# One decoder kernel: layer 1's pairs in a row, or the next pair's projections, norms and first scores placed among the experts of the current one

## The chip, the cores and the metric

The kernel runs on one core of a Trainium2 chip. Its engines are TensorE (PE in the rows; its weight loads are PEld), VectorE (DVE), ScalarE (ACT), GpSimd (POOL) and the sync engine (SP, which here only issues DMAs). The metric is the device time of one execution in microseconds (us); lower is better.

## The reference

Eight sequences of 256 tokens with 256 features go through two decoder layers. The change concerns only the second, layer 1. Per sequence it computes:

```
x = x + attention(layernorm(x))       # 16 heads of 16, rotated q and k, decayed causal scores,
                                      # softmax, only the top 13 of each row are kept
x = x + depool(rmsnorm(layernorm(x)) @ W_in.T + b_in, rmsnorm(ctx))   # scan over ctx, gathered back
x = x + moe(layernorm(x))             # gates from the mean row (top 2 of 8), 8 experts 256 -> 256
                                      # with gelu, all computed, weighted by the gates
```

Layer 0 before it ends with a routed expert block, so that the first thing that layer 1 does with a sequence is to gather its two expert rows per token and add them, weighted, to x.

## The kernel before

The program is written engine by engine: in `layer1` each engine has its own function, and the order of the instructions on an engine is the order in which that function calls them. Everything between engines is a semaphore wait. The eight sequences are worked on in four pairs; b = (i, h) is sequence h (0 or 1) of pair i, B[0] and B[1] are the two of the current pair, `after` the two of the next. Each h has four PSUM banks, `bank[h][0..3]`. A DVE, ACT or PE instruction on the heads works on a group of four heads; with two sequences and four groups a pair has eight rows of attention work, `steps`, numbered here row 0 to row 7, the two sequences taking turns.

The steps of one pair in their order:
- **The head.** PE turns the normed rows (`turn_rows`, L190), projects q and k (L1728, 512 columns), ACT copies them out, DVE rotates them (L1953 to L1957), PE turns them per group (L1737), ACT copies that (`qkT`), PE makes the first scores (L1709, L1717) and the values (L1745).
- **The rows.** For each row DVE finds the eight largest (L1969), takes them out (L1973), finds the next eight (L1979) and keeps what reaches the 13th (L1986), with ACT's exponentials (L1633) in between. PE turns the kept weights (L1812), makes the next scores of this sequence, multiplies by the values (L1765, `weighted`) and turns the heads back (L1774). Patch states (L1784, L1796) go between.
- **The tail.** `attention_rows` (L1993, L1995) divides, PE turns and projects out (L1834), DVE adds (L2002) and makes statistics, POOL the power of -1/2 (L1547), DVE norms (L182), PE turns (L190), projects in (L1847), and the same again for the norm before the experts.
- **The experts.** Eight experts for each sequence on PE (L1860), Gelu on ACT (L1680), accumulation on DVE (L2072), the gates beside them (L1869, L1675, L2027 to L2039). In between DVE adds the gathered rows of the next pair (`combine`, L1934) and makes its first norm. Then PE turns the sum back (L1877) and DVE writes y.

POOL gathers the rows of the next pair at the start of a pair (L1537), marks the patch places (`pick`, L1558), and adds the depooled rows (L1563, L1571). In front of the four pairs stands an opening for pair 0: gather, combine, norm.

The loads of layer 1's constants (`layer1_loads`) are issued by the sync engine in layer 0, after the first pair of it. The wait for them is a DVE wait in the expert block of layer 0.

## Time and profile before

| | us |
|---|---|
| median of 3 runs | 1115.0 (1113.77 to 1122.06) |
| the profiled execution, its own time | 1117.69 |
| span of the profiled execution | 1115.9 |
| mean granted TensorE clock in it | 0.908 |
| PE, DVE, ACT, POOL busy | 909.7, 757.8, 465.6, 196.3 |

The span runs from the first to the last instruction; 1.8 us lie around it. The busy times are sums over the whole program, of which layer 0 takes the first half and layer 1 the time from about 580 us on. No engine is busy throughout layer 1, so what limits it has to be read stage by stage. A granted clock of 1.00 is TensorE's full 2.4 GHz, 0.50 is 1.2 GHz; a number between them means that a stretch had some of each.

### The profile page before, as it was taken

Reading aid. Unit: us, or ns where it says so; the run is one execution under the profiler, and the core shown is the slowest. Engines: PE = TensorE matmul, PEld = TensorE weight load, DVE = VectorE, ACT = ScalarE, POOL = GpSimd, SP = SyncE. Lnnn points to the kernel's source line nnn. Section 1 sums busy time; section 2 is a strip of 40 time slices with the busy share of each in tenths; the row PEclk is TensorE's granted clock in tenths of the full one; section 3 lists DMA queues with packets and bytes.
Section 4 is the critical chain, followed back from the end, with each engine's and each line's share of the span. In section 5 each row is a group of like instructions: output and inputs, shape, how many; then the busy total and the mean of one; then the engine's idle time right before and its main releaser. Section 6 shows DMA issues by size and latency. Waiting matters only on the chain. (4 is left out here: it accounts for less than half of the span.)

```text
span 1115.9 us, 21559 instructions
## 1 busy us (share of the span) xinstructions
PE 909.7 (82%) x8056; PEld 704.8 (63%) x8056; DVE 757.8 (68%) x2889; ACT 465.6 (42%) x1270; POOL 196.3 (18%) x262
## 2 busy tenths in 40 slices
PE   7979989988977519999955786987789786998788
PEld 5857767766754407677643665865567565766567
DVE  3587686688678503423426996789957997679954
ACT  3053243334325113223302663656645664556635
POOL 3202140131131131001012301130020401120020
PEclk9999978999986759999987898998999888997999
DMA  7340010030000055356310100010000100000000
GB/s 275 112 166 20 24 44 20 1 123 21 1 8 7 1 149 167 125 185 216 109 38 24 40 3 1 1 58 2 2 1 20 40 3 1 1 20 2 2 1 19
DMA packets 42312, 57.32 MB, mean 51 GB/s; under 512 B 7202, under 2 KB 35409, under 8 KB 41952
## 3 DMA queue, kind: packets, MB, share of 16 engines
q1 hardware_dynamic: 35584, 40.01, 11.1%
q0 software_dynamic: 5248, 14.69, 4.0%
q10 hardware_dynamic: 1376, 1.25, 0.4%
q8 instruction: 63, 1.03, 0.4%
q14 instruction: 41, 0.34, 0.1%
HBM read 45.97 MB, written 11.53 MB: 52 GB/s over the span
## 5 line engine op out<-in xcount | busy, mean ns | idle before, releaser
L1860 PE MATMUL bank<-xnT_b,l_expert_w 128*128 128x256 f32 x512 | 114.7, 381 | 3.7 <-ACT xnT_b L1596 3.7
L1860 PEld LDWEIGHTS bank<-xnT_b,l_expert_w 128*128 128x128 f32 x512 | 95.8, 190 | 16.9 <-ACT xnT_b L1596 4.7
L1812 PE MATMUL bank<-identf,kept 128*128 128x128 f32 x384 | 69.7, 330 | 30.8 <-DVE kept L1986 30.6
L576 ACT ACTIVATE probs<-bank,nmax 128x256 f32<-128x256 f32 x128 | 59.6, 474 | 80.5 <-DVE nmax L1039 80.5
L1633 ACT ACTIVATE exps<-bank,nmax_b 128x256 f32<-128x256 f32 (+7 forms) x256 | 76.1, 384 | 32.9 <-DVE shared L1973 32.8
L1812 PEld LDWEIGHTS bank<-identf,kept 128*128 128x128 f32 x384 | 53.1, 169 | 45.0 <-DVE kept L1986 44.4
L1302 PE MATMUL bank<-rowsT,w 128*128 128x320 f32 x256 | 75.5, 456 | 0.0
L1986 DVE SCALAR_TENSOR_TENSOR kept<-bank,top,exps 128x256 f32<-128x256 f32 (+7 forms) x256 | 72.9, 348 | 2.8 <-ACT exps L1633 2.8
L1973 DVE MATCH_REPLACE8 shared<-top,bank 128x256 f32<-128x256 f32 (+7 forms) x256 | 73.7, 292 | 0.0
L1266 ACT ACTIVATE hid<-bank,b 128x320 f32<-128x320 f32 x64 | 33.7, 527 | 95.1 <-PE bank L1302 95.1
L1596 ACT ACTIVATE shared<-bank 128x512 f32<-128x512 f32 x96 | 56.4, 597 | 40.4 <-PE bank L1812 39.7
L1302 PEld LDWEIGHTS bank<-rowsT,w 128*128 128x128 f32 x256 | 50.7, 201 | 21.5 <-issue 3.3
L1969 DVE MAX8 top<-bank 128x8 f32<-128x256 f32 (+7 forms) x256 | 57.7, 290 | 1.2 <-issue 1.2
L434 POOL TENSOR_TENSOR rstd<-var,mhalf 128x2 f32<-128x2 f32 x24 | 17.5, 728 | 223.0 <-DVE var L174 220.3
L1979 DVE MAX8 top<-shared 128x8 f32<-128x256 f32 (+7 forms) x256 | 56.3, 284 | 0.0
L1312 PE MATMUL bank<-w,hid 128*128 128x256 f32 x256 | 55.9, 379 | 0.0
L1312 PEld LDWEIGHTS bank<-w,hid 128*128 128x128 f32 x256 | 48.6, 190 | 7.1
L1380 DVE TENSOR_TENSOR outr<-bank,b 128x256 f32<-128x256 f32 x16 | 6.8, 424 | 67.6 <-PE bank L1312 67.6
L793 PE MATMUL bank<-identf,probs 128*128 128x128 f32 x256 | 43.3, 318 | 10.1 <-DVE probs L1048 9.6
L793 PEld LDWEIGHTS bank<-identf,probs 128*128 128x128 f32 x256 | 34.6, 164 | 21.8 <-DVE probs L1048 14.7
L1680 ACT ACTIVATE hid_b<-bank,l_expert_b 128x256 f32<-128x256 f32 x96 | 38.6, 478 | 22.7 <-PE bank L1860 22.6
L1036 DVE TENSOR_REDUCE smax<-bank 128x2 f32<-128x512 f32 x64 | 43.8, 684 | 5.8 <-PE bank L783 5.6
(243 smaller groups left out, 1976.9 us busy)
## 6 DMA issues: line engine op xcount, KB each, us to landing
w<-in_L_ffn_w SPq DMA_DIRECT2D x16, 1024.0 KB, 8.1
src<-in_ctxT SPq DMA_DIRECT2D x8, 512.0 KB, 3.4
patch<-in_ctx POOLq DMA_DIRECT2D x8, 512.0 KB, 5.3
slots<-zeros POOLq DMA_DIRECT2D x8, 320.0 KB, 9.0
l_expert_w<-in_L_ffn_expert_wT SPq DMA_DIRECT2D x1, 2048.0 KB, 10.0
rows<-slots SPq DMA_DIRECT2D x8, 256.0 KB, 5.3
expert_rows<-outr SPq DMA_DIRECT2D x8, 256.0 KB, 2.3
y_dram<-y SPq DMA_DIRECT2D x8, 256.0 KB, 2.2
```

What stands on the lines that cost most here:

```text
L576: act.activation(probs[h][:, j, :], bank[h][j // 2][:, (j % 2) * S:(j % 2 + 1) * S], ACT.Exp, bias=nmax[h][:, ch, j:j + 1], scale=XD ** -0 ...
L793: last = pe.transpose(bank[h][j // 2][:, ((j % 2) * TB + s) * P:((j % 2) * TB + s + 1) * P], probs[h][:, j, s * P:(s + 1) * P], identf[:, :])
L1302: last = pe.matmul(bank[h][j % 4][:, 0:CAP], w1[h][:, c, j * P:(j + 1) * P], rowsT[h][:, c, :], start=(c == 0), stop=(c == DT - 1))
L1312: last = pe.matmul(bank[h][t][0:n, 0:D], hid[h][:, j, s0:s0 + n], w2[h][:, j, :], start=(j == 0), stop=(j == FT - 1))
L1596: act.activation(out, psum, ACT.Copy, **kw).then_inc(done, 1)
L1633: last = act.activation(exps[h][:, o:o + n], bank[h][q][:, o % 512:o % 512 + n], ACT.Exp, bias=nmax[h][:, k:k + 1], scale=RD ** -0.5)
L1812: last = pe.transpose(bank[h][q][:, n * P:(n + 1) * P], kept[h][:, o:o + P], identf[:, :])
L1860: last = pe.matmul(bank[h][e % 3][:, o * S:(o + 1) * S], g["expert_w"][:, k, e * D + o * P:e * D + (o + 1) * P], xnT[h][:, k * S:(k + 1) * ...
L1969: dve.max(top1[h][:, k, :], bank[h][o // 512][:, o % 512:o % 512 + n]).then_inc(top1_r.sems[h], 1)
L1973: dve.match_replace(rest[h][:, o:o + n], top1[h][:, k, :], bank[h][o // 512][:, o % 512:o % 512 + n], -3.0e38).then_inc(rest_r.sems[h], 1)
L1979: dve.max(top2[h][:, k, :], rest[h][:, o:o + n]).then_inc(top2_r.sems[h], 1)
L1986: dve.scalar_tensor_tensor(kept[h][:, to:to + n], bank[h][o // 512][:, o % 512:o % 512 + n], top2[h][:, k, TOPK - 9:TOPK - 8], exps[h][:, ...
```

## The change

Only `layer1` changes. Layer 0 and the block of its experts are the same, the issue of `layer1_loads` on the sync engine among them: it stands in the same place in both programs.

- The head is taken out of a pair. Pair i+1's four q and k projections, its values, its rotation, its turned heads and its first scores are issued during pair i: q and k of token tile 0 behind rows 5 and 6, q and k of tile 1 and the values in the tail, the rotation in the tail and among the experts, the eight groups of turned heads one after each of eight experts, the first scores behind experts 11 and 15. On DVE the first row of pair i+1 (all but the keeping) goes among the experts too. All of it uses bank 3 of each sequence. A new tile `nextT` holds the turned rows, and the rotation's scratch (`turned`) now lies in `exps`.
- The gather, the combination and the first norm run two pairs ahead (`later`). The combination moves from DVE (four instructions for a sequence) to POOL (six: four products, two sums), except for pair 0. The opening therefore does pair 1 as well: its gather, its combination on POOL, its norm on DVE, its turned rows on PE.
- `attention_rows` of B[0] stands inside row 7 instead of behind it, and its out-projection before the turned kept weights of row 7. `weighted` and `heads_back` follow each row at once.
- Of B[1], the norm and the in-projection move into the first experts of B[0], and experts 3 and 4 of B[0] come before expert 0 of B[1].
- Semaphores count up through the whole layer; the waits and clears at the end of a pair (`finish`) and the small instructions that only stood beside a wait (`idle`, `idle_v`) are gone.

```
         def _(pe):
...
+            def body(i, has_after, has_later):
+                B, after, later = pairs(i)
+                steps = [(b, gr) for gr in range(NG) for b in B]
+                for n, (b, gr) in enumerate(steps):
+                    if n == len(steps) - 1:
+                        if has_after:
+                            pe.wait_ge(*av_r(B[0]))
+                            queries_keys(after[0], 1, 3)
+                        turn_heads(B[0])
+                        out_projection(B[0])
+                    turn_kept(b, gr)
+                    if 1 <= n < len(steps) - 1:
...
+                        if done == 2 and has_after:
+                            pe.wait_ge(*av_r(c, 3))
+                            queries_keys(after[c[1]], 0, 3)
                     if gr < NG - 1:
                         scores(b, gr + 1)
+                    weighted(b, gr)
+                    heads_back(b, gr)
+                if has_after:
+                    pe.wait_ge(*qk_r(after[0]))
+                    values(after[0])
+                turn_normed(N5, B[0], 2)
                 turn_heads(B[1])
+                in_projection(B[0])
                 out_projection(B[1])
+                if has_after:
+                    pe.wait_ge(*av_r(B[1]))
+                    queries_keys(after[1], 1, 3)
                 turn_normed(N6, B[0], 0)
+                if has_after:
+                    pe.wait_ge(*qk_r(after[1]))
+                    values(after[1])
+                for n, (e, h) in enumerate(EXPERTS):
...
+                    for k in range(2):
+                        if has_after and QKT_AT[k] <= n < QKT_AT[k] + NG:
...
+                            turn_heads_in(after[k], gr, 3)
+                        if has_later and n == LATER_AT[k]:
+                            pe.wait_ge(*qkT_r(after[k]))
+                            turn_rows(later[k], 3)
...
         def _(pool):
...
+            def combine(b):
...
+                pool.wait_ge(*got_in(b))
+                for t in range(TB):
+                    for k in range(2):
+                        pool.tensor_tensor(got[h][:, 2 * t + k, :], got[h][:, 2 * t + k, :], wts[h][:, t, k:k + 1].broadcast_to([P, D]),
+                                           ALU.mult).then_inc(scaled.sem, 1)
+                pool.wait_ge(*scaled((i - 1, h)))
+                both = got[h][:, :, :].rearrange("p (t k) d -> p t k d", k=2)
+                pool.tensor_tensor(x, x, both[:, :, 0, :], ALU.add).then_inc(comb.sem, 1)
+                pool.wait_ge(*comb((i - 1, h), 1))
+                pool.tensor_tensor(x, x, both[:, :, 1, :], ALU.add).then_inc(comb.sem, 1)
```

The order of the instructions at the places that matter. First the opening on DVE. Here `got` are the gathered rows, `xn_b` the normed rows, `turned` the scratch of the rotation, `top` the first maxima of row 0. Before, from the last combination on:

```order
L182 TENSOR_SCALAR xn_b<-x_all,mv_b,rstd_b 128x256 x4
L97 ISA x4
L1953 TENSOR_TENSOR turned<-qk,l_rope_sin 128x256 x2
L1954 TENSOR_TENSOR shared<-qk,l_rope_cos 128x32x16
L1957 TENSOR_TENSOR shared<-shared,turned 128x32x16
```

And after, from the fourth rotation to the first maxima:

```order
L2088 TENSOR_TENSOR exps<-qk,l_rope_sin 128x256 x2
L2089 TENSOR_TENSOR shared<-qk,l_rope_cos 128x32x16
L2092 TENSOR_TENSOR shared<-shared,exps 128x32x16
L168 BN_STATS stats_b<-x_all 128x6 x2
L172 BN_AGGR mv_b<-stats_b 128x2 x2
L174 TENSOR_SCALAR var_b<-mv_b 128x2
L168 BN_STATS stats_b<-x_all 128x6 x2
L172 BN_AGGR mv_b<-stats_b 128x2 x2
L174 TENSOR_SCALAR var_b<-mv_b 128x2
L182 TENSOR_SCALAR xn_b<-x_all,mv_b,rstd_b 128x256 x4
L2099 MAX top<-bank 128x8 x8
```

The statistics and the norm of pair 1 now stand between the last rotation and the first maxima of pair 0, and they wait for POOL's combination of pair 1.

Second, PE at the end of a pair's experts and the head behind them, before; the first digit of a bank is the sequence h, the second the bank's number:

```order
L1860 MATMUL bank10<-xnT_b1,l1_expert_w 128x256 x4
L190 MATMUL bank00<-identf,xn_b0 128x128 x4
L1860 MATMUL bank11<-xnT_b1,l1_expert_w 128x256 x4
L1877 MATMUL bank03<-identf,turned0 128x128 x4
L190 MATMUL bank10<-identf,xn_b1 128x128 x4
L1877 MATMUL bank13<-identf,turned1 128x128 x4
L1728 MATMUL bank02<-l1_qkv_w,xnT_b0 128x512 x2
L1728 MATMUL bank03<-l1_qkv_w,xnT_b0 128x512 x2
L1728 MATMUL bank12<-l1_qkv_w,xnT_b1 128x512 x2
L1728 MATMUL bank13<-l1_qkv_w,xnT_b1 128x512 x2
L1737 MATMUL bank00<-identf,shared0 128x128 x4
```

And after, PE from B[1]'s norm (`xn_b1`) to the fourth group of turned heads (`shared0`) of the next pair, in the middle of the experts:

```order
L190 MATMUL bank10<-identf,xn_b1 128x128 x4
L1898 MATMUL bank10<-xnT_b1,l1_expert_w 128x256 x4
L1907 MATMUL bank13<-l1_gate_w,pooledb1 128x8 x2
L1804 MATMUL bank03<-identf,shared0 128x128 x4
L1898 MATMUL bank02<-xnT_b0,l1_expert_w 128x256 x4
L1804 MATMUL bank03<-identf,shared0 128x128 x4
L1898 MATMUL bank11<-xnT_b1,l1_expert_w 128x256 x4
L1804 MATMUL bank03<-identf,shared0 128x128 x4
L1898 MATMUL bank00<-xnT_b0,l1_expert_w 128x256 x4
L1804 MATMUL bank03<-identf,shared0 128x128 x4
```

The turned heads moved from behind the experts to between them, one group after each expert, all through one bank, so that each group waits for ACT's copy of the one before.

Third, PE in the tail, from the last `weighted` of a pair to its first expert, after:

```order
L1951 MATMUL bank13<-identf,attT1 128x128 x2
L1793 MATMUL bank03<-l1_qkv_w,nextT0 128x256 x4
L190 MATMUL bank02<-identf,xn_b0 128x128 x4
L190 MATMUL bank10<-identf,xn_b1 128x128 x4
L1885 MATMUL bank01<-l1_win_w,xnT_b0 128x256 x4
L1872 MATMUL bank11<-l1_attn_out_w,attT1 128x256 x4
L1784 MATMUL bank13<-l1_qkv_w,nextT1 128x512 x2
L190 MATMUL bank00<-identf,xn_b0 128x128 x4
L1793 MATMUL bank13<-l1_qkv_w,nextT1 128x256 x4
L1898 MATMUL bank00<-xnT_b0,l1_expert_w 128x256 x4
```

Between the steps of B[0]'s chain (L190, L1885, L190, L1898) there now stand the values of the next pair (L1793), its q and k (L1784) and B[1]'s out-projection (L1872); before, this place held B[0]'s and B[1]'s norms and in-projections and nothing else.

## Rows read from the trace of the kernel before

**Rows 1.** Windows: length, PE, PEld, DVE, ACT, POOL busy (instructions), granted clock, DMA.

```profile
594.20:612.31 18.11, 14.05 (x113) 8.43 (x114) 11.98 (x37) 5.66 (x12) 1.71 (x3) 0.78 0.01 1
669.23:797.96 128.73, 105.99 (x1308) 83.21 (x1308) 106.57 (x452) 71.56 (x181) 22.84 (x26) 0.93 0.05 14
797.96:925.67 127.71, 105.26 (x1308) 82.79 (x1308) 106.56 (x452) 71.35 (x181) 22.82 (x26) 0.93 0.05 14
925.67:1053.78 128.11, 106.62 (x1308) 84.20 (x1308) 106.02 (x448) 71.38 (x181) 14.61 (x16) 0.92 0.02 6
1053.78:1115.90 62.12, 47.98 (x342) 40.05 (x342) 36.12 (x115) 28.70 (x70) 5.64 (x8) 0.96 0.03 9
```

**Rows 2.** Windows inside pair 1: some of its rows, its tail, experts and head.

```profile
757.00:765.00 8.00, 6.91 (x127) 5.76 (x128) 8.00 (x43) 4.74 (x13) 0.00 (x0) 0.64 0.01 2
...
802.90:825.10 22.20, 16.26 (x150) 12.33 (x150) 14.32 (x47) 7.28 (x21) 4.96 (x7) 0.92 0.00 1
825.10:854.80 29.70, 29.70 (x146) 26.25 (x147) 20.70 (x58) 17.23 (x39) 3.09 (x3) 1.00 0.00 1
854.80:868.95 14.15, 12.59 (x118) 7.56 (x117) 10.62 (x25) 6.39 (x14) 0.39 (x2) 1.00 0.11 38
```

**Rows 3.** DVE in order of time: the opening's norm, the first maxima, a negated maximum.

```profile
597.48 0.73 DVE L182 TENSOR_SCALAR xn_b<-x_all,mv_b,rstd_b 128x256 f32<-128x256 f32 x2 [0.27 <-POOL rstd_b L1547]
...
612.31 1.81 DVE L1969 MAX8 top<-bank 128x8 f32<-128x256 f32 x8
...
751.88 0.80 DVE L1976 TENSOR_SCALAR nmax_b<-top 128x8 f32<-128x8 f32 x1
```

**Rows 4.** Groups by line on POOL in pair 1: busy, mean ns, idle before.

```profile
L1537 POOL DMA_INDIRECT got<-expert_rows,rows_i x9 | 9.3, 1037 | 3.0 <-issue 3.0
...
L1571 POOL TENSOR_TENSOR x_all<-x_all,depool_all 128x512 f32<-128x512 f32 x2 | 2.5, 1268 | 0.0
```

**Rows 5.** POOL products of the combination's form: least, median, most ns, first and last start.

```profile
L468 POOL TENSOR_TENSOR xv<-vb,mask_col x16: 608/618/992, 41.2 to 323.5; 128x256 f32<-128x256 f32 x16
```

**Rows 6.** DVE in order of time, row 7 of pair 1 (start, length, instruction, [idle, releaser]).

```profile
797.96 0.42 DVE L1969 MAX8 top<-bank 128x8 f32<-128x256 f32 x1
...
802.01 1.76 DVE L1979 MAX8 top<-shared 128x8 f32<-128x256 f32 x8
803.70 2.26 DVE L1986 SCALAR_TENSOR_TENSOR kept<-bank,top,exps 128x256 f32<-128x256 f32 x8
...
811.14 0.35 DVE L1993 RECIPROCAL attr<-att 128x32 f32<-128x32 f32 x1 [3.13 <-ACT att L1596]
```

**Rows 7.** PE in order of time, tail, experts and head of pair 1.

```profile
808.98 0.87 PE L1765 MATMUL bank<-shared,vals 128*32 128x128 f32 x40 [0.26 <-ACT shared L1596]
...
810.84 1.99 PE L1834 MATMUL bank<-l_attn_out_w,attT 128*128 128x256 f32 x8
...
817.98 1.99 PE L1847 MATMUL bank<-l_win_w,xnT_b 128*128 128x256 f32 x8 [0.93 <-ACT xnT_b L1596]
...
825.10 1.99 PE L1860 MATMUL bank<-xnT_b,l_expert_w 128*128 128x256 f32 x8 [0.93 <-ACT xnT_b L1596]
...
833.36 19.24 PE L1860 MATMUL bank<-xnT_b,l_expert_w 128*128 128x256 f32 x88
...
857.18 7.11 PE L1728 MATMUL bank<-l_qkv_w,xnT_b 128*128 128x512 f32 x16
864.12 1.91 PE L1737 MATMUL bank<-identf,shared 128*128 128x128 f32 x16
...
867.23 1.30 PE L1717 MATMUL bank<-qkT 16*32 16x256 f32 x64
```

**Rows 8.** ACT in order of time, the second gate of pair 1.

```profile
834.40 1.28 ACT L1675 ACT_TABLE_LOAD   x1
```

**Rows 9.** Page groups of ACT: busy, mean ns of one, idle before, releaser.

```profile
L1596 ACT ACTIVATE shared<-bank 128x512 f32<-128x512 f32 x96 | 56.4, 597 | 40.4 <-PE bank L1812 39.7
...
L1680 ACT ACTIVATE hid_b<-bank,l_expert_b 128x256 f32<-128x256 f32 x96 | 38.6, 478 | 22.7 <-PE bank L1860 22.6
```

More of the change, by code:

```diff
@@ L1587, in _ @@
+            for i in range(PAIRS):
+                body(i, i < PAIRS - 2)
         @block.scalar
@@ new lines, in exponentials, with kept_turned, states_out @@
+                last.then_inc(exp_r.sems[h], 1)
+            def kept_turned(b, gr):
+                h = b[1]
+                for q in range(3):
+                    out = keptT3[h][:, 0, :, :] if q == 2 else keptT3[h][:, 1:3, 1 - q, :]
+                    copy(out, bank[h][q][:, :].rearrange("p (a n) -> p a n", a=2), kT_r.sems[h], kT_psum(b, 3 * gr + q + 1))
+            def states_out(b):
+                h = b[1]
+                copy(state[h][:, :, :].rearrange("p t n -> p (t n)"), bank[h][3][:, :], st_r.sem, st_psum(b))
@@ new lines, in expert @@
+            def expert(b, e):
+                h = b[1]
+                if e == 0:
+                    pe.wait_ge(*N6["xts"](b))
+                if e >= 3:
+                    pe.wait_ge(*e_r(b, e - 2))
+                for o in range(DT):
+                    for k in range(DT):
+                        last = pe.matmul(bank[h][e % 3][:, o * S:(o + 1) * S], g["expert_w"][:, k, e * D + o * P:e * D + (o + 1) * P],
+                                         xnT[h][:, k * S:(k + 1) * S], start=(k == 0), stop=(k == DT - 1))
+                last.then_inc(e_psum.sems[h], 1)
```

1013 lines of the change are left out of this document (555 added, 458 removed).

## The prediction


> **What bounds the kernel now.** I read the windows first, cut where a pair's row 7 begins, since the same moment exists in both programs (layer 0, half of the span, is left alone by the change): three intervals of 128.73, 127.71 and 128.11 us, and 62.12 us from the last row 7 to the end [rows 1]. In such an interval PE works 106 us and DVE 106.5, so neither is full; the time is set stage by stage. The windows inside pair 1 show it [rows 2]. Among the rows DVE is busy 8.00 of 8.00 us: it is the bound there, at any clock. The tail takes 22.20 us with PE busy 16.26 and DVE 14.32: a chain between engines. The experts take 29.70 us with PE busy 29.70 at clock 1.00: PE is the bound. The head takes 14.15 us, in which DVE's rotation and PE's projections wait for each other.
>
> So the change can win at most the head and some of the tail's idle time, it cannot shorten the rows, and whatever PE gets among the experts makes that stretch longer.
>
> **The opening: +9.2 us.** DVE reaches the first maxima at 612.31 today [rows 3]. After the change it must first have pair 1's statistics and norm. POOL's power for pair 0 is over at about 597.5 (the norm that waits for it starts at 597.48 [rows 3]). Four small copies ahead of it add 0.3. Eight gathers of 1.04 us with 0.3 between them are 10.4 us with a start of 0.5 [rows 4]: 608.7. A sequence's combination is four products of 0.62 [rows 5] and two sums of 1.27 [rows 4], 5.0 us; two are 10.0. DVE's rotations run until about 612 beside the first, for which I add 0.8: 619.5. Then statistics 1.1, power 0.7, norm 0.7: 622.1, which is 9.8 later than 612.31. Rows 0 to 6 at 7.94 us each plus 0.7 for POOL beside them give 678.4 for row 7, against 669.23 today, where the first row waits for its scores and exponentials: +9.2. No other engine has work that could use this gap.
>
> **A row.** Row 7 of pair 1 starts at 797.96; the second maxima start 4.05 later, the keeping 5.74 later and ends at 8.0 [rows 6]. First maxima take 1.73 of the 4.05, taking out 2.32, the second maxima 1.69, keeping 2.2 before the next row starts: 7.94 from row to row. The change moves none of the rows off DVE, and PE's and ACT's orders in them still leave slack, also at half clock.
>
> **One interval, from row 7 (time 0) to row 7 of the next pair.** The links are read from the old tail: `weighted` starts 1.86 before the out-projection, with ACT, PE and ACT between [rows 7]; from the in-projection over sum, statistics, power, norm, turn and copy to the first expert 7.12, the same again from the out-projection to the in-projection (817.98 less 810.84) [rows 7]. PE prices: eight matmuls of 256 columns about 1.8, experts 1.735 each (88 matmuls, 11 experts, 19.1 us), q and k of one tile 1.72 (four of them in 6.94), a group of heads turned 0.45 (16 in 1.9), scores 1.5 [rows 7].
> - *Row 7.* PE first does q and k of B[1]'s successor, 0.5 to 2.2, then `weighted` of row 6; ACT gives B[0]'s last heads at 4.8. `attention_rows`, now inside the row, wants them at 4.05: 0.75 of waiting and 1.05 of work, so row 7 ends at 9.8, not 8.0.
> - *Tail.* B[0]'s out-projection ends at 9.6. Row 7's turned weights and `weighted` follow until 12.8, heads back at 14.1; POOL and DVE give B[0]'s norm at 13.3. PE's order then is: values to 15.8, two turns to 16.7, in-projection 17.7 to 19.5 (it waits for ACT, which has copied the values first), B[1]'s out-projection to 21.3, q and k to 23.0, turn to 23.7, values (after a copy) to 25.65. The first expert starts at 25.65; today at 27.14 (825.10 less 797.96). So the tail has taken in 8.8 us of PE's head work (three tiles of q and k in this stretch, two of values) and is 1.5 shorter.
> - *Experts.* Sixteen experts are 27.8 us, gates 0.8, two norm turns and B[1]'s in-projection 2.7, eight groups of heads 3.6, two turned rows 0.9, first scores of one sequence 1.5, one turn back 0.45: 37.6. Two waits come on top. Expert 0 of B[1] waits for B[1]'s norm: 1.15. The second group of heads waits for ACT, which stands behind the gate of B[1] (DVE rotates for 2.0 us ahead of it) and a table load of 1.28 [rows 8]: 2.65. Together 41.4: the last expert ends at 67.05. Today it is 29.70.
> - *Handing over.* Gelu, accumulation, turning back, y: 4.15, to 71.2. Row 0 has had its maxima among the experts.
> - *Rows.* First maxima of row 1 1.73, keeping of row 0 2.3, copies 0.3, the rest of row 1 6.2, rows 2 to 6 five times 7.94: 50.3, to 121.5.
>
> To this I add 0.6 in the two intervals in which POOL combines beside the rows: the negated maximum took 0.80 us for eight elements beside POOL's L1558 [rows 3], and one or two of them per pair will meet a product or a sum. Another 0.5 is for half clock: windows among the rows stand at 0.64 [rows 2]. That gives 122.6 twice. The third has no `later`: 120.8. Against 128.73, 127.71 and 128.11 [rows 1] these are -6.1, -5.1 and -7.3, together **-18.5**. What is late next in each interval is PE among the experts.
>
> A rule of the Trainium skill speaks against moving the combination: by its page "SBUF — State Buffer", section "Who interferes with whom", a DVE instruction with two SBUF inputs contends with a GpSimd instruction that reads SBUF, one of them waiting for the whole of the other. The rotation has two such inputs, so by that rule POOL would stand still from 608.7 to 612, 3.3 us in place of my 0.8, and the time would be 2.5 us more. The slow negated maximum above agrees with the page's kind of wait; the rotation beside a GpSimd sum is in no row here.
>
> **The end: -2.0 us.** The last pair has no head work. Row 7 ends at 9.05 (`attention_rows` inside, no wait), B[0]'s chain reaches the first expert at 21.3 instead of 27.1, the experts with B[1]'s norm, in-projection and one wait of 1.1 end at 54.0, and 5.7 us of Gelu, sum and store follow: 59.7. With 0.4 for the clock that is 60.1 against 62.12 [rows 1].
>
> **Costed at nothing:** the loads of layer 1's constants, which are issued at the same place in both programs, whatever the short description says of them; `finish`, whose waits lie where DVE waits for the projections anyway; the memsets of 0.06 us; y and its store, off the path but for the last.
>
> **Sum:** 9.2 - 18.5 - 2.0 = -11.3 us. The profiled execution took 1117.7 with what lies around its span, so 1106.4 for an execution like it. That execution is 2.7 above the median of the runs; from the median, 1115.0, I get 1104. A measurement here can tell about 1%, 11 us, from no change.
>
> **The rivals.**
> - *Fewer waits than counted.* My two waits among the experts (3.8 us an interval) and the one in row 7 rest on ACT's and DVE's order and may come out shorter; the hand-over too. PE's 106 us of work [rows 1] leave room. At 2.5 us less an interval: -8, 1096. For it: PE runs without a gap for 29.70 us today. Against it: every group of heads uses one bank. Chance 0.22.
> - *Longer chains.* The tail is now a line of some fifteen hand-overs between PE, ACT, DVE and POOL with head work in front of each. Half a us more in four of them is 2 us a pair, +8: 1112, within 1% of before. With the full blocking on POOL above it is 1114. Chance 0.25.
> - *The clock.* Slower than before. PE's stretch from row 7 to the last expert, 67 us, is now on the path nearly throughout, and each us of PE work done at 1.2 GHz costs another. Today the experts run at 1.00, but windows with little PE work are followed by 0.64 [rows 2], and the new waits lie among the experts. It turns the gain into a loss from 11.3/4 = 2.8 us of such work per pair beyond mine; at 6 us it is +24: 1128. Against it: the stretch is denser than the old tail. Chance 0.08.
> - *The pipeline is not one.* If the second group of heads and those behind it waited for Gelu each time, a slot would be 1.735 + 0.2 + 0.9 for two Gelus + 0.6 for the copy [rows 9] + 0.45 = 3.9 instead of 2.2 us, for eight slots 14 us an interval, and the head would be back: 1104 + 3 x 14 = 1146. ACT has about 0.5 us of slack per slot in my order and is never behind for long. Chance 0.03.
>
> **How the numbers follow.** The forecast, 1100 to 1108, has 0.42; the rivals 0.22, 0.25, 0.08 and 0.03. The range leaves out the last two and the outer parts of the first two: 1093 to 1117. Faster by over 1%, below 1103.9: nearly all of the first rival (0.22) and a good half of the forecast's case (0.25), 0.47. Slower by over 1%: 0.08. The rest 0.45.
>
> **What would show it.** In the changed kernel's profile: the first maxima of pair 0 near 622, with DVE idle for some 6 us before it, waiting for POOL; intervals from row 7 to row 7 of 121 to 123; an expert stretch of about 41 us in which PE has one wait of one and one of two to three us near its sixth expert; the head gone. I am wrong if rows take longer than 7.94 us (then POOL or PE disturbs DVE), if the expert stretch is not near 41, or if the opening costs much less or more than nine.

## The result and the profile after

The changed kernel took 1109.97 us in the median of 20 executions (1105.5 to 1115.81), the kernel before 1118.71 (1111.07 to 1122.06) in 20 beside it: ratio 0.9938, 95% interval [0.9919, 0.9957], which is 5 to 9 us less. I had forecast 1104, 11.3 us less. Run again with the first experiments it gave 0.9904 [0.9872, 0.9937], 9.9 us less. So there is a gain of 0.6 to 1%; it was forecast too large, and from a median of three runs that lay 3.7 us below that of twenty.

The profiled execution took 1113.51 with a span of 1110.7, against 1117.69 and 1115.9. The windows of the changed kernel, cut as in [rows 1]: from layer 1's first copy to the first maxima of pair 0, the three intervals from row 7 to row 7, and the end (length, then PE, PEld, DVE, ACT and POOL busy, granted clock, DMA share, GB/s).

```profile
584.89:629.00 44.11, 21.43 (x220) 14.32 (x220) 29.12 (x69) 9.78 (x23) 32.26 (x35) 0.75 0.17 49
684.96:806.91 121.95, 104.04 (x1308) 84.38 (x1308) 103.67 (x435) 70.50 (x181) 32.34 (x34) 0.92 0.05 15
806.91:926.72 119.81, 101.97 (x1308) 82.89 (x1308) 103.11 (x432) 70.51 (x181) 15.07 (x14) 0.93 0.02 6
926.72:1046.02 119.30, 99.68 (x1294) 81.89 (x1295) 99.79 (x417) 68.54 (x175) 13.09 (x12) 0.92 0.02 6
1046.02:1110.70 64.68, 50.23 (x304) 41.87 (x302) 35.83 (x114) 28.45 (x69) 5.62 (x6) 0.90 0.03 9
```

Against 128.73, 127.71 and 128.11 in [rows 1] the intervals are 6.8, 7.9 and 8.8 us shorter, together 23.5. The end is 2.6 longer, at a clock of 0.90 in place of 0.96. The first window has its counterpart in the kernel before, 32.94 us; the changed opening is 11.2 longer.

```profile
579.37:612.31 32.94, 14.05 (x113) 8.43 (x114) 21.19 (x57) 5.89 (x13) 10.36 (x14) 0.65 0.11 33
```

That window starts at 579.37, the new one at 584.89. These 5.5 us are layer 0, whose code is the same. To learn what they are worth I profiled the kernel before once more (below): in the two profiles its layer 1 repeats to 0.03 us a stretch, and only its start moves. So I compare layer 1 alone, from its first copy to the end of the span: 536.5 us before, 525.8 after (529.8 in a second profile of the changed kernel, below).

**The opening after.** DVE in order of time (start, length, instruction, [idle before it, releaser]): the third and fourth rotation, the second sequence's statistics, the first maxima.

```profile
612.71 1.22 DVE L2088 TENSOR_TENSOR exps<-qk,l_rope_sin 128x256 f32<-128x256 f32 x2
...
615.90 1.59 DVE L2088 TENSOR_TENSOR exps<-qk,l_rope_sin 128x256 f32<-128x256 f32 x2
617.41 1.76 DVE L2089 TENSOR_TENSOR shared<-qk,l_rope_cos 128x512 f32<-128x512 f32 x1
619.20 1.63 DVE L2092 TENSOR_TENSOR shared<-shared,exps 128x512 f32<-128x512 f32 x1
...
625.75 0.75 DVE L168 BATCH_NORM_STATS2 stats_b<-x_all 128x6 f32<-128x256 f32 x2 [3.84 <-POOL x_all L1543]
...
629.00 1.81 DVE L2099 MAX8 top<-bank 128x8 f32<-128x256 f32 x8
```

And POOL beside it: the first of its gathers, then the two combinations.

```profile
603.36 1.07 POOL L1524 DMA_INDIRECT got<-expert_rows,rows_i  x1 [0.17 <-issue]
...
613.70 3.50 POOL L1537 TENSOR_TENSOR got<-got,wts 128x256 f32<-128x256 f32 x4
617.28 1.34 POOL L1541 TENSOR_TENSOR x_all<-x_all,got 128x512 f32<-128x512 f32 x1
618.69 1.59 POOL L1543 TENSOR_TENSOR x_all<-x_all,got 128x512 f32<-128x512 f32 x1
620.25 2.77 POOL L1537 TENSOR_TENSOR got<-got,wts 128x256 f32<-128x256 f32 x4
```

The chain is the forecast one, with two waits of DVE for POOL (3.84 us and, for the power, 0.33). The gathers take 10.3 us, as worked out. But side by side both engines slow down: a rotation, 2.0 us alone, takes 3.2 and 4.9, and POOL's first combination 6.55 (613.70 to 620.25) where the forecast had 5.0.

**An interval after.** PE in order of time in pair 0: the first expert, then the place where the turned heads of the next pair (L1804) stand between the experts.

```profile
709.82 1.89 PE L1898 MATMUL bank<-xnT_b,l_expert_w 128*128 128x256 f32 x8
...
725.21 1.89 PE L1898 MATMUL bank<-xnT_b,l_expert_w 128*128 128x256 f32 x8
729.16 0.66 PE L1804 MATMUL bank<-identf,shared 128*128 128x128 f32 x4 [2.06 <-ACT qkT L1611]
729.66 3.25 PE L1898 MATMUL bank<-xnT_b,l_expert_w 128*128 128x256 f32 x8
732.70 0.97 PE L1804 MATMUL bank<-identf,shared 128*128 128x128 f32 x4
733.50 1.89 PE L1898 MATMUL bank<-xnT_b,l_expert_w 128*128 128x256 f32 x8
```

The first expert starts 24.86 us behind row 7 (forecast 25.65; 27.14 before). The wait of two to three microseconds is where it was forecast, 2.06. Behind it PE is at half clock for one expert and one group of heads (729.66 to 733.50, granted clock 0.56), 3.8 us in place of 2.2. In pair 1 of the same execution it is not:

```profile
851.12 0.66 PE L1804 MATMUL bank<-identf,shared 128*128 128x128 f32 x4 [2.06 <-ACT qkT L1611]
851.61 1.89 PE L1898 MATMUL bank<-xnT_b,l_expert_w 128*128 128x256 f32 x8
```

**The end after.** PE in the last pair's tail and at its first expert; the rows of the kernel before are in [rows 7].

```profile
1051.57 1.11 PE L190 MATMUL bank<-identf,xn_b 128*128 128x128 f32 x4 [1.55 <-DVE xn_b L2134]
1053.37 3.78 PE L1872 MATMUL bank<-l_attn_out_w,attT 128*128 128x256 f32 x8 [0.69 <-ACT attT L1611]
...
1068.82 0.66 PE L190 MATMUL bank<-identf,xn_b 128*128 128x128 f32 x4 [1.82 <-DVE xn_b L182]
1070.40 2.87 PE L1898 MATMUL bank<-xnT_b,l_expert_w 128*128 128x256 f32 x8 [0.93 <-ACT xnT_b L1611]
```

The out-projection takes 3.78 us, 1.99 in [rows 7]: it is on the path, at a granted clock of 0.50, which is 1.2 GHz. The first expert, 24.4 us behind row 7 (forecast 21.3), is partly at half clock too (0.67 in its 2.87 us). In the last pair no q, k and values of a next pair stand in the tail, and PE waits there.

### The profile page after: what moved, and what is told of

It reads as the page before. It is cut to its first block and busy times, and to the rows that moved or that the text cites. A ratio compares the mean times of both kernels' runs of the same rounds, so it can differ in the third digit from the quotient of the medians.

```text
span 1110.7 us, 21450 instructions
## 1 busy us (share of the span) xinstructions
PE 906.4 (82%) x8056; PEld 711.9 (64%) x8056; DVE 752.9 (68%) x2833; ACT 462.6 (42%) x1270; POOL 226.7 (20%) x282
## 5 line engine op out<-in xcount | busy, mean ns | idle before, releaser
L1898 PE MATMUL bank<-xnT_b,l_expert_w 128*128 128x256 f32 x512 | 121.0, 386 | 4.6 <-ACT xnT_b L1611 4.6
L1898 PEld LDWEIGHTS bank<-xnT_b,l_expert_w 128*128 128x128 f32 x512 | 95.8, 193 | 17.6 <-ACT xnT_b L1611 5.8
L1838 PE MATMUL bank<-identf,kept 128*128 128x128 f32 x384 | 65.9, 325 | 28.5 <-DVE kept L2125 28.5
L1838 PEld LDWEIGHTS bank<-identf,kept 128*128 128x128 f32 x384 | 53.4, 168 | 38.6 <-DVE kept L2125 37.8
L1302 PEld LDWEIGHTS bank<-rowsT,w 128*128 128x128 f32 x256 | 50.3, 200 | 21.3 <-issue 3.0
L1695 ACT ACTIVATE hid_b<-bank,l_expert_b 128x256 f32<-128x256 f32 x96 | 39.8, 472 | 33.8 <-PE bank L1898 33.7
L1548 POOL TENSOR_TENSOR rstd_b<-var_b,mhalf_b 128x2 f32<-128x2 f32 x24 | 18.3, 763 | 171.0 <-DVE var_b L174 171.0
L793 PE MATMUL bank<-identf,probs 128*128 128x128 f32 x256 | 43.1, 317 | 10.8 <-DVE probs L1048 10.5
## 6 DMA issues: line engine op xcount, KB each, us to landing
l_expert_w<-in_L_ffn_expert_wT SPq DMA_DIRECT2D x1, 2048.0 KB, 11.2
```

The lines of the kernel that those rows point to most:

```text
L793: last = pe.transpose(bank[h][j // 2][:, ((j % 2) * TB + s) * P:((j % 2) * TB + s + 1) * P], probs[h][:, j, s * P:(s + 1) * P], identf[:, :])
L1302: last = pe.matmul(bank[h][j % 4][:, 0:CAP], w1[h][:, c, j * P:(j + 1) * P], rowsT[h][:, c, :], start=(c == 0), stop=(c == DT - 1))
L1838: last = pe.transpose(bank[h][q][:, n * P:(n + 1) * P], kept[h][:, o:o + P], identf[:, :])
L1898: last = pe.matmul(bank[h][e % 3][:, o * S:(o + 1) * S], g["expert_w"][:, k, e * D + o * P:e * D + (o + 1) * P], xnT[h][:, k * S:(k + 1) * ...
```

## The experiments

The three theories: the opening is late through POOL (gathers behind the power of pair 0, then the combinations beside the rotations); the intervals vary with half clock behind PE's wait of 2.06 us; the end is long because half clock falls on its path. Layer 1 by stretches, each from one profiled execution (us; "opening" runs to row 7 of pair 0, "sum" from the first copy to the end of the span):

| kernel | opening | interval 1 | 2 | 3 | end | sum | ratio of times |
|---|---|---|---|---|---|---|---|
| before | 89.86 | 128.73 | 127.71 | 128.11 | 62.12 | 536.5 | |
| before again | 89.89 | 128.72 | 127.68 | 128.10 | 62.11 | 536.5 | 1.0009 |
| changed | 100.07 | 121.95 | 119.81 | 119.30 | 64.68 | 525.8 | 0.9938 |
| changed again | 100.38 | 121.95 | 122.48 | 119.30 | 65.73 | 529.8 | 0.9904 |
| opening on DVE | 95.78 | 120.33 | 119.80 | 119.31 | 64.68 | 519.9 | 0.9874 |
| early gather | 94.08 | 122.00 | 119.82 | 119.32 | 65.38 | 520.6 | 0.9857 |
| POOL waits | 101.72 | 121.86 | 121.51 | 119.31 | 65.66 | 530.1 | 0.9932 |
| gates first | 103.35 | 119.61 | 119.16 | 119.11 | 64.05 | 525.3 | 0.9870 |
| gap filled | 100.36 | 120.29 | 121.54 | 119.33 | 63.07 | 524.6 | 0.9874 |
| work in the last pair | 100.36 | 121.96 | 122.48 | 119.30 | 63.14 | 527.2 | 0.9900 |
| all three | 93.87 | 119.66 | 119.17 | 118.69 | 63.49 | 514.9 | 0.9840 |
| all, trimmed | 93.60 | 121.34 | 119.16 | 119.75 | 61.48 | 515.3 | 0.9847 |
| two parts | 93.87 | 119.64 | 119.16 | 118.67 | 63.15 | 514.5 | 0.9785 |
| all, gap filled | 93.51 | 121.31 | 119.17 | 119.75 | 62.52 | 516.3 | 0.9802 |

No experiment puts the head back behind the experts by itself. What the move of the head is worth is therefore read from the intervals of the two kernels; the experiments test what stands in the way of more.

**The changed kernel again.**

> The changed kernel once more, nothing edited. In its first profile layer 1 began 5.5 us later than in the profile of before, though nothing ahead of layer 1 was changed. If that is the spread of single executions, a new profile shows another start of layer 1 (the first copies of the gather's row numbers were at 584.9 us; before had 579.4), while the distance from there to the first maxima stays 44.2 us and the intervals from row 7 to row 7 stay 121.9, 119.8 and 119.3 us within 0.5. If it belongs to the changed program, the start stays within a microsecond of 584.9. The ratio to before is expected at 0.992 to 0.996.

1109.04 us (1101.99 to 1111.47), 0.9904 [0.9872, 0.9937]. The first copy stands at 579.86: the 5.5 us of layer 0 were of that one execution. The intervals were expected to repeat within 0.5 us; the second is 122.48 in place of 119.81. It has half clock behind PE's wait of 2.06 us, as the first has, and a clock of 0.90 in the first 10 us of its row 7, which puts all that follows 1.0 us later. In the end the clock is 0.50 over the first 10 us:

```profile
1043.97:1053.97 10.00, 6.64 (x59) 4.89 (x58) 8.65 (x43) 5.22 (x14) 0.00 (x0) 0.50 0.01 2
```

**The kernel before again.**

> The kernel before, unchanged, with a profile of its own: how far its stretches vary from one execution to the next. If layer 0's clock varies with the execution alone, its first copy of layer 1 lies anywhere from 575 to 586 us, as in the five profiles of the changed kinds, and the distance from there to the first maxima of pair 0 (32.9 us), to row 7 of pair 0 (89.9) and the intervals (128.73, 127.71, 128.11) and the end (62.12) repeat to 0.5 us each except where clock windows differ. Time 1118, ratio 1.00.

1117.96 us, 1.0009 [0.9982, 1.0036]; first copy at 574.50. Three of its windows, which repeat those of [rows 1]:

```profile
574.50:607.46 32.96, 14.01 (x113) 8.39 (x114) 21.20 (x56) 5.89 (x13) 10.35 (x14) 0.65 0.12 33
...
664.39:793.11 128.72, 105.97 (x1308) 83.17 (x1308) 106.60 (x452) 71.45 (x181) 22.81 (x26) 0.93 0.05 14
...
1048.89:1111.00 62.11, 48.00 (x342) 40.10 (x342) 36.15 (x115) 28.67 (x70) 5.63 (x8) 0.96 0.03 9
```

In the fourteen profiles the first copy lies between 574.5 (a kernel before) and 584.9 (a changed one), the other twelve at 575 to 583, the first profile of before (579.4) among them: no difference in the start can be laid to the loads of the constants.

**Pair 1's combination in the opening on DVE**, behind the rotations. This cut and that of the early gather leave out the semaphore counts that follow from them.

```diff
 (pool)  for h in range(2):
-            combine((1, h))
-        for h in range(2):
             power(N4, (1, h))
 (dve)   for h in range(2):
             for t in range(TB):
                 rope((0, h), t)
         for h in range(2):
+            combine((1, h))
+        for h in range(2):
             first_stats((1, h))
```

> One part of the change undone: pair 1's combination in the opening is made by DVE (as pair 0's is), not by POOL. Theory of the port: DVE's third and fourth rotation took 3.2 and 4.9 us instead of 2.0 because POOL's products and sums ran beside them, and POOL's combination of the first sequence 6.5 us instead of 5.0. Then all four rotations take 2.0 us each here and the first maxima come 38.6 us after layer 1's first copies instead of 44.2, and the kernel gains 5 to 6 us. Rival: the rotations are late because ACT's copies of q and k are late; then they stay as long as they were and the gain is at most the 2 us by which DVE combines faster than POOL.

1103.86 us, 0.9874 [0.9842, 0.9906], 5.2 below the changed kernel beside it. Rotations are back at 2.0 us, and the combination of both sequences is one row on DVE:

```profile
610.74 3.25 DVE L2069 SCALAR_TENSOR_TENSOR x_all<-got,wts,x_all 128x256 f32<-128x256 f32 x8
```

The first maxima come 39.8 us behind the first copy, 44.4 in the changed kernel beside it; 38.6 had been expected. Moving this combination to POOL cost 4.6 us in the opening: 12 us on POOL stand for 3.3 on DVE, which was idle.

**POOL waits for the rotations**, so that nothing overlaps.

```diff
+            pool.wait_ge(*rope_r((0, 1)))
             for h in range(2):
                 combine((1, h))
```

> The changed kernel, but in the opening POOL's combination of pair 1 waits until DVE has finished the last rotation of pair 0, so the two no longer run side by side. Contention costs more than the overlap wins (the long blocking of my second estimate): rotations back to 2.0 us each and over at about 612 to 613, the two combinations 5.0 us each, first maxima no later than in the changed kernel (44.1 to 44.4 us behind the first copy) or earlier. Overlap wins more: the combinations start 2 to 3 us later than today and last 10.0 us against 12.0 today (from 609.0 to 621.0), so the first maxima come 1 to 2 us later, 45 to 46 us behind the first copy. Time 1109 to 1111 by either: what tells them apart is the trace.

1110.37 us, 0.9932 [0.9908, 0.9957]. POOL undisturbed, products and two sums:

```profile
607.78 2.32 POOL L1537 TENSOR_TENSOR got<-got,wts 128x256 f32<-128x256 f32 x4 [3.20 <-DVE shared L2093]
610.19 1.28 POOL L1541 TENSOR_TENSOR x_all<-x_all,got 128x512 f32<-128x512 f32 x1
611.54 1.27 POOL L1543 TENSOR_TENSOR x_all<-x_all,got 128x512 f32<-128x512 f32 x1
612.78 2.33 POOL L1537 TENSOR_TENSOR got<-got,wts 128x256 f32<-128x256 f32 x4
```

A combination is the 5.0 us of my sum. The first maxima come 45.7 us behind the first copy, 1.3 and 1.6 later than in the two profiles with the overlap: so the overlap pays, but contention takes 2.0 us of it (12.05 for two combinations against 10.0), where I had put 0.8.

**Pair 1 gathered early**, its row numbers and weights into tiles of their own, its rows into `hid`, and combined on DVE, one sequence on either side of the rotations.

```diff
 (pool)  for h in range(2):
             gather((0, h))
+        gather((1, 0))
         for h in range(2):
             power(N4, (0, h))
+        gather((1, 1))
-        for h in range(2):
-            gather((1, h))
-        for h in range(2):
-            combine((1, h))
 (dve)
+        combine((1, 0))
+        first_stats((1, 0))
         for h in range(2):
             for t in range(TB):
                 rope((0, h), t)
-        for h in range(2):
-            first_stats((1, h))
+        combine((1, 1))
+        first_stats((1, 1))
```

> The changed kernel with another opening: pair 1's rows are gathered right behind pair 0's (its first sequence ahead of the power of pair 0), into tiles of their own, and are combined on DVE, the first sequence ahead of the rotations and the second behind them. My theory says that the opening is late because pair 1's combination waits for eight gathers that stand behind pair 0's power, and is then worked through on POOL beside DVE's rotations: with both gone, from the first copy of layer 1 to the first maxima of pair 0 about 36 us (changed kernel 44.1 and 44.4, combination on DVE alone 39.8, before 32.9), and 3 to 4 us less in the time than with the combination on DVE alone, about 1100. The rival, that the gathers cost the same wherever they stand because pair 0's power and norm are then pushed back behind them on POOL: 39 to 40 us, and the time of the kernel with the combination on DVE. The intervals from row 7 to row 7 stay at 119.3 to 122.5 by both.

1101.66 us, 0.9857 [0.9825, 0.9889]. First maxima at 37.4 us (36 expected), row 7 at 94.1 (95.8 with the combination on DVE alone): 1.7 us less there, half of what was expected. The first maxima are 2.5 earlier, but the third row then comes 0.7 later, since the keeping of row 0 now waits for ACT's exponentials:

```profile
623.03 2.39 DVE L2133 SCALAR_TENSOR_TENSOR kept<-bank,top,exps 128x256 f32<-128x256 f32 x8 [0.52 <-ACT exps L1658]
```

**B[1]'s gates ahead of the rotation** that kept ACT from copying the first group of heads.

```diff
                     if n == 3:
+                        gate_tops(B[1])
                         if has_after:
                             rope(after[1], 0)
-                        gate_tops(B[1])
```

> Two DVE steps change places among the experts: the gate of the second sequence comes before the rotation of the next pair's tile, not behind it. PE waited 2.1 us there for ACT's copy of turned heads, with ACT behind the gate's exponential and its table load. Theory that this wait is on the path: it falls below 0.5 us and each of the three intervals is 1.5 to 2 us shorter, 4 to 6 us in all. Rival: what PE loses there DVE or the next wait takes back; the intervals stay within 0.5 us.

1104.84 us, 0.9870 [0.9839, 0.9901], 4.2 below the changed kernel beside it. PE's wait is 1.40, not below 0.5 as expected, and what follows is at full clock, in all three intervals:

```profile
727.01 0.66 PE L1804 MATMUL bank<-identf,shared 128*128 128x128 f32 x4 [1.40 <-ACT qkT L1611]
727.50 1.89 PE L1898 MATMUL bank<-xnT_b,l_expert_w 128*128 128x256 f32 x8
```

The first two intervals are 2.3 and 3.3 us shorter than in the changed kernel beside it. The shorter wait explains 0.7 of each, half clock behind the wait 1.6 to 1.7 (the table has both intervals without it, 120.33 and 119.80, with the wait unchanged), and the half clock in row 7 the last 1.0 of the second, which the exchange does not touch. The third interval, where no half clock was, is only 0.2 shorter: neither the 1.5 to 2 us for each nor the rival's half of one came about. The 4.2 us are the difference of two medians of six whose intervals overlap.

In the opening, which this edit leaves alone, the same contention as above fell another way: POOL ran the products of its first combination undisturbed and DVE stood.

```profile
608.67 4.31 DVE L2088 TENSOR_TENSOR exps<-qk,l_rope_sin 128x256 f32<-128x256 f32 x2
```

```profile
608.95 2.33 POOL L1537 TENSOR_TENSOR got<-got,wts 128x256 f32<-128x256 f32 x4
611.36 1.34 POOL L1541 TENSOR_TENSOR x_all<-x_all,got 128x512 f32<-128x512 f32 x1
```

The Trainium skill, page "SBUF — State Buffer", section "Who interferes with whom", says that of a DVE instruction with two SBUF inputs and a GpSimd instruction that reads SBUF one waits for the whole of the other, by the order of issue. These rows agree in that POOL lost nothing while DVE waited. But the two DVE instructions, 0.76 us alone, took 3.55 us more, which is longer than any two of POOL's instructions here: DVE waited for several in a row.

The first maxima still come 44.16 us behind the first copy, as in the changed kernel. What is later is row 7, at 103.35 us, 3 more. The last rotation ended 3.8 us later, so PE waited 4.59 us for it and then turned the second sequence's heads at half clock (3.64 us; in the changed kernel 1.94, behind a wait of 1.63):

```profile
620.02 3.64 PE L1804 MATMUL bank<-identf,shared 128*128 128x128 f32 x16 [4.59 <-DVE shared L2092]
```

Its scores and values followed at half clock too, ACT's copies and exponentials behind them, and the keeping of row 0 waited 3.02 us for the exponentials. So the 3 us come from contention and half clock together.

**The gap filled**: the expert ahead of PE's wait computes its first half twice (useless work).

```diff
-                for o in range(DT):
+                for o in ((0, 0, 1) if again else (0, 1)):
...
-                    expert(B[h], e)
+                    expert(B[h], e, has_after and n == QKT_AT[0] + 1)
```

> The changed kernel, but the expert ahead of the second group of turned heads computes the first half of its product twice (useless work of about 0.87 us, with the same result), inside the time that PE waits there for ACT. If the interval of 122 us instead of 119.5 comes from the half clock that follows PE's wait of 2.06 us, the wait falls to about 1.2, no expert behind it is at half clock, and all three intervals are 119.2 to 120: 2.5 us less in each that was long, a time of 1105 to 1107 against about 1109. If the wait itself costs (ACT's copy comes when it comes and the clock has nothing to do with it), the intervals stay as they are, some of 119.8 and some of 122 to 122.5.

1103.68 us, 0.9874 [0.9842, 0.9906], below the 1105 to 1107 expected.

```profile
838.53 2.75 PE L1898 MATMUL bank<-xnT_b,l_expert_w 128*128 128x256 f32 x12
842.49 0.66 PE L1804 MATMUL bank<-identf,shared 128*128 128x128 f32 x4 [1.20 <-ACT qkT L1611]
842.98 1.89 PE L1898 MATMUL bank<-xnT_b,l_expert_w 128*128 128x256 f32 x8
```

No expert is at half clock, and the second group of heads starts no earlier than before, 44.2 us behind row 7. The first interval is 120.29; with the combination on DVE it is 120.33, where the wait of 2.06 us stayed and no half clock followed. So the clock made the interval long and not the wait. The second interval is still 121.54, not the 120 at most that was expected, since row 7's first 10 us had a clock of 0.83 in it, which cost 1.7 us: a second place where half clock comes. Over all profiles, with the wait left at 2.06 us, half clock followed it in 7 of the 12 first and second intervals (and in none of the 6 third ones); with 1.4 us or less in none of 18.

**Useless work in the last pair**, of the size of q and k of one tile, in rows 5 to 7.

```diff
+                        else:
+                            pe.wait_ge(*av_r(B[0]))
+                            filler(0)
...
+                        if done == 2 and not has_after:
+                            pe.wait_ge(*av_r(c, 3))
+                            filler(c[1])
```

> Work is added, with no use for the result: in the last pair PE makes the three products of q and k size at rows 5 to 7 that the other pairs make there for their successor (into the same bank, read by nobody). Theory of the clock: the last pair's tail and first experts are longer than summed (first expert 24.4 us after row 7 instead of 21.3, the out-projection 3.6 instead of 1.8 us, granted clock 0.67 in the first ten us) because PE has idle stretches there that the other pairs fill. Then the clock of that stretch rises to 0.9 or more, the first expert comes at 21.5 to 22.5 and the end is 2 to 4 us earlier. Rival: the chain itself is what takes long; then the end stays or is up to 1.7 us later, for the added work.

1108.27 us, 0.9900 [0.9867, 0.9932]: no difference from the changed kernel beside it that can be measured. The profile does show the expected place at full clock (1.00 in the first 10 us), and another at half:

```profile
1051.18 1.99 PE L1877 MATMUL bank<-l_attn_out_w,attT 128*128 128x256 f32 x8 [0.69 <-ACT attT L1611]
...
1064.63 0.66 PE L190 MATMUL bank<-identf,xn_b 128*128 128x128 f32 x4 [1.82 <-DVE xn_b L182]
1066.21 3.67 PE L1903 MATMUL bank<-xnT_b,l_expert_w 128*128 128x256 f32 x8 [0.93 <-ACT xnT_b L1611]
```

The out-projection is back at 1.99, the end at 63.14 against 65.73. The first expert comes at 22.85 us, later than the 21.5 to 22.5 expected, and is at half clock, behind waits of 1.82 and 0.93 us. Among the kernels of the table are all four cases of these two places. Both at half clock: an end of 64.68. Only the out-projection: 63.07 (gap filled) and 63.15 (two parts). Only the first expert: 63.14 (here). Neither: 61.48 (trimmed, below). Each is worth about 1.6 us. The out-projection took 3.78 us in all eight profiles of kernels of the changed kind without useless work in the last pair, and 2.0 in the four with it.

**All three**, with three more useless products ahead of the last pair's first expert; then **trimmed** to one and a half of them. The cut shows the trimmed form's products; those of rows 5 to 7 are as above.

```diff
+                else:
+                    pe.wait_ge(*av_r(B[1]))
+                    filler(1)
                 turn_normed(N6, B[0], 0)
+                if not has_after:
+                    filler(1, 1)
```

> The early gather of pair 1 together with B[1]'s gates ahead of the rotation of tile 0 of its successor, and with useless products in the last pair (of the size of q and k of one tile in rows 5 to 7, as in the kernel with such products, and three more of 0.86 us each between B[1]'s out-projection and the first expert; they add work and their results go nowhere). If the parts add: opening -8 us, two intervals of three at about 119.5 instead of 122.2 in those executions in which they are long, -3 to -5, end -3 to -4 because the last tail and the first expert then run at full clock: about 1109 less 14 to 16, 1093 to 1095. If the useless products only move the half clock to another place, the end stays at 63 to 65 us and the time is 1096 to 1098. If the first expert is still at half clock with products right ahead of it (2.9 to 3.7 us instead of 1.9), a lack of work ahead of it is not its cause.

> As the kernel with all three parts (early gather, B[1]'s gates first, useless products in the last pair), but with fewer of these products between B[1]'s out-projection and the first expert: there PE waits 1.82 and 0.93 us, and the three products put there took 3.6 and 1.9 us, so the first expert stood 24.86 us behind row 7. Now 1.72 us of them go into the first wait and about 0.5 to 0.9 into the second. If the terms of my sum for the end hold once the clock does, the first expert comes at 21.5 to 22.5 us, the experts take 32.7 and 5.9 follow: the end is 60 to 61 us against 63.49, the time 1096.5 to 1098. If the first expert falls back to half clock, the end is 62 to 64 and the time that of the kernel with all, 1099.6.

1099.64 us, 0.9840 [0.9804, 0.9875], and 1099.75, 0.9847 [0.9809, 0.9886]. Both times expected for the first, 1093 to 1095 and 1096 to 1098, were missed. A product is 1.72 us and not the 0.86 that I had written, so the first kernel's stand on the path: its end is wholly at full clock, yet 63.49. Trimmed:

```profile
1057.07 1.02 PE L1798 MATMUL bank<-l_qkv_w,nextT 128*128 128x512 f32 x2
1058.16 1.99 PE L1911 MATMUL bank<-xnT_b,l_expert_w 128*128 128x256 f32 x8
```

```profile
1035.32:1096.80 61.48, 51.14 (x314) 40.39 (x314) 35.96 (x114) 28.06 (x68) 5.63 (x6) 0.99 0.03 10
```

At a clock of 0.99 the end is 61.48, where 60.1 was forecast, and the first expert comes at 22.84 us, not at 21.5 to 22.5. DVE shows a wait at B[0]'s `attention_rows` in row 7 of this kernel:

```profile
1040.00 0.35 DVE L2156 RECIPROCAL attr<-att 128x32 f32<-128x32 f32 x1 [0.55 <-ACT att L1619]
1040.39 0.69 DVE L2158 TENSOR_TENSOR xn_b<-att,attr 128x512 f32<-128x512 f32 x1
```
The time expected, 1096.5 to 1098, was missed: this profile has half clock in row 7 of pairs 0 and 2, and its first interval is 121.34 for it.

**Two parts**: early gather and gates first, no useless work. **All, gap filled**: the trimmed kernel with the half expert.

> The early gather of pair 1 and B[1]'s gates ahead of the rotation of tile 0 of its successor, and nothing else: no useless work. Layer 1, from its first copy to the end of the span, took 525.8 and 529.8 us in the two profiles of the changed kernel, 520.6 with the early gather, 525.3 with the gates first. If the two parts add, 516 to 518 us, and a time of 1098 to 1101. If the useless products in the last pair are worth what its end showed (61.5 us in place of 64.7 to 65.7), this kernel is 2 to 3 us above the one with fewer of them; if they are worth nothing, it is level with it, at 1099 to 1100.

> As the kernel with three parts and fewer useless products, and the expert ahead of the second group of turned heads computes the first half of its product twice, inside PE's wait of 1.4 us there. If that wait was long enough to bring half clock now and then, the intervals are 119.0 to 119.5 more often and the time is 1 to 2 us less than without it, 1097 to 1099. If with the gates first no half clock is left among the experts (none in the six intervals of the two kernels that have them first), this gives nothing: 1099 to 1100, and a profile whose three intervals are as before, apart from half clock in row 7.

1095.78 us (1088.47 to 1100.56), 0.9785 [0.9740, 0.9830], and 1097.93, 0.9802 [0.9760, 0.9843], on the same chip. The best kernel is the one without useless work, 23 us below the kernel before. It came out lower than expected, 1095.78 for 1098 to 1101 and 514.5 us of layer 1 for 516 to 518. The half expert left the three intervals as they were without it, 121.31, 119.17 and 119.75. The windows of the kernel of two parts, from row 7 of pair 0 on; the last is the end's first 10 us:

```profile
672.68:792.33 119.65, 101.80 (x1308) 82.71 (x1308) 103.84 (x436) 70.60 (x180) 33.35 (x34) 0.93 0.05 15
...
1030.15:1093.30 63.15, 48.64 (x304) 40.54 (x302) 35.85 (x114) 28.50 (x69) 5.62 (x6) 0.93 0.03 9
1030.15:1040.15 10.00, 6.57 (x60) 4.92 (x59) 9.05 (x44) 4.96 (x14) 0.00 (x0) 0.67 0.01 2
```

Useless products shorten the end by up to 1.7 us against these 63.15, and no time shows it: the expectation that they are worth 2 to 3 us was wrong. That the kernel without them is even the faster one (0.9785 beside 0.9847 and 0.9802) is explained by nothing here.

## Why the forecast was too large

By the two profiles of the changed kernel the terms are, against forecast +9.2, -18.5 and -2.0, sum -11.3: opening +10.2 and +10.5; intervals -23.5 and -20.8; end +2.6 and +3.6; sum -10.7 and -6.7. That the first of these sums is close to the forecast is luck: the intervals made up for the end.

- **The end is the step that failed**: "The end: -2.0 us" with "0.4 for the clock". It was mis-sized by 4.6 and 5.6 us. In the last pair the path runs through PE's out-projection and first expert, and half clock doubled the first (3.78 us) and stretched the second (2.87). The clock rival had the mechanism, but I had laid it among the experts of the three intervals and judged the stretch dense; in the last pair, where the head work is missing, it is not. With the clock put right (trimmed kernel) the end is 61.48, 1.4 above the forecast: the first expert stands 22.84 us behind row 7, not 21.3. Of this, 0.7 is a useless product, which ends at 1041.8, ahead of B[0]'s turned heads, which are ready at 1041.1, and 0.55 a wait in `attention_rows` where I had none (0.29 in the first profile of the changed kernel). The useless product is no part of the changed kernel, so the clock is the larger part of its miss: 1.6 us at each of the two places.
- **The intervals** were better than forecast by 0.7, 2.8 and 1.5 us (121.95, 119.81 and 119.30 for 122.6, 122.6 and 120.8); in the second profile by 0.7, 0.1 and 1.5. Row to row 7.94 us, the wait of B[1]'s norm (0.93 for 1.15), the wait at the second group (2.06 for 2.65) and the expert stretch (831.77 to 872.9 in pair 1, 41.1 for 41.4) were where they were put. The 0.6 us for POOL combining beside the rows I had placed in two intervals. It belongs in one: the combinations stand beside the rows of pair 0, in the opening, and of pair 1, in the first interval. There the size was right, 0.5 us (120.33 against 119.80 with the combination on DVE and no half clock). The 0.5 for half clock was the wrong kind of term: it comes whole or not at all, 1.6 to 1.7 us behind the wait and 1.0 or 1.7 in row 7, in some intervals, and nothing in others.
- **The opening** was right in its chain and its gathers; the mis-sized term is the rotation beside POOL, 0.8 us. The combinations took 12.05 us, 2.0 more than undisturbed. DVE was idle for 4.2 us, not for some 6, as its own rotations took 4 us longer. By the rule of the Trainium skill, page "SBUF — State Buffer", section "Who interferes with whom", the prediction had put 3.3 us in place of the 0.8; the 2.0 measured lie between. Two engines that wait in turn would give such a figure, but no row shows the wait inside an instruction.
- **The base.** The median of three runs, 1115.0, was 3.7 below that of twenty. Of the 6 us between 1104 and 1110 this is the larger part; the rest is the gain, 8.7 us (9.9 in the second run) for 11.3.
- **Costed at nothing**, rightly as far as the profiles go: the loads, whose place is the same, `finish`, the memsets.

The rivals: the waits were a little shorter than counted, the chains not longer, and the pipeline is one. The clock rival's mechanism did come. By the differences above it cost 4.8 us in the first profile (1.6 in an interval, 3.2 in the end) and 8.5 in the second (1.6, 2.7 and 4.2), short of the 11.3 that would have undone the gain. What stays open is why the changed kernel gave 0.9938 once and 0.9904 once; the intervals of the two overlap, and in the two profiles the clock spreads layer 1 by 4 us.

## What to carry to other kernels

A schedule that fills a pipeline's waits with the next item's work has none to put in for the last item: cost the last one on its own, at both clock levels, for each PE step on its path. Before work goes from a fast engine to a slow one "off the path", look at the first item, where there is nothing to hide it: here 3.3 us on idle DVE became 12 on POOL. And look at what stands behind a short wait of PE among dense work, not only at the wait: here half clock behind 2.06 us cost 1.6 us more in 7 of 18 intervals, and an exchange of two lines, which made the wait 1.40, ended it.

## What the hardware showed that I had not expected

- The kernel before repeated its layer 1 to 0.03 us a stretch in two profiles, all its half clock included; the changed one did not (525.8 and 529.8).
- Behind the same wait of 2.06 us on PE half clock came in 7 of 18 intervals; behind 1.4 us or less in none of 18. In row 7 it came in some profiles and not in others with the same code there, even of the same kernel (clock 1.00 and 0.90 in the changed kernel's pair 1).
- DVE and POOL contending share the loss in two ways: in the changed kernel both slowed (rotations of 3.2 and 4.9 us, products of 3.50), with the gates first one DVE row of 0.76 us took 4.31 while POOL's first four products took their undisturbed 2.33. The two combinations together took 12.05 us either way; row 7 came 3 us later in the second, where PE turned heads at half clock behind the late rotation.
